# Fourier layers: one product turns a pixel block and transforms it along y; the last layer's inverse along y comes out as channels by rows

## The chip, the cores and the metric

One core of one Trainium2 chip runs the whole program in one launch. The metric is the device time of that core in microseconds, the median of three runs. Everything is float32.

## The reference, cut to what matters

The program is a chain of five parts: a small Fourier neural operator that makes 64 tokens out of each image, an attention with L1 distances, a sliced attention, a multi-query attention and a mixture of experts. Only the first part is touched:

```python
h = conv1x1(concat([x, grid]), p_w, p_b)            # 8 images, 64x64 pixels, 32 channels
for i in range(4):
    x_ft = rfft2(h)                                 # only 24 x-modes and 12 y-modes are kept
    out_ft = einsum over channels with fw[i] on the kept modes, zero elsewhere
    x1 = irfft2(out_ft)
    x1 = relu(conv1x1(x1, w1_w[i], w1_b[i]))
    h = h + conv1x1(x1, w2_w[i], w2_b[i])
h = conv1x1(relu(conv1x1(h, q1_w, q1_b)), q2_w, q2_b)
```

The kernel keeps the spectrum of `h` and never `h` itself: after each layer it transforms only the ReLU's output, mixes it by `w2` and adds it to the kept modes. What the output needs of each layer (`q1` after `w2`) is added up in PSUM as it comes (`fno_mid`).

## The kernel before, in words

`fno_stage` (L170) is one block, the first of the program; the next block starts when it has ended. TensorE fills six PSUM banks of 512 columns in turn (`bank`); VectorE ("v") and ScalarE ("a") empty them, in most steps by turns. The order is a table, `fno_steps` (L160): each step has a number of fills per layer, and each fill its owner. `fill(name, k)` (L469) waits until the fill six before has been emptied; `emptied(pe, l, n)` waits for one fill's eviction; `step_in_sbuf` (L227) waits for the last evictions of a step on both engines. The engines run the same code for layers 0 to 2 in a loop (`layers`, L292), and for layer 3, with `last` true, behind it.

One layer on TensorE (L468), with the fills of each step:

- `proj` 1, `modes` 3 (products on the kept modes), `mix1` 6 (`w1`, L499), `inv_x` 6 (inverse along x, L507), `turn_y` 8 (transposes, L514);
- `inv_y` 16 (L522): inverse along y, two products a fill, 256 moving columns each, with the constants `by` as the stationary operand. The evictions do the ReLU into `relu_u` (pixels on the partitions, 256 columns of image and channel for each of 32 blocks `xh` of 128 pixels);
- `turn_r` 16 (L537): four transposes a fill turn `relu_u` into `r_t` (channels on the partitions, pixels in the columns), a ring of eight buffers. `project(k - 2)` (L524, L528) is issued behind fill k: four products of 32 output rows side by side, from `r_t`. Layer 3 ends here;
- `fwd_y` 8 (L550): forward along y, eight products a fill with a block of `relu_u` as the stationary operand and the 48 columns of `fy` moving. Its evictions scatter into `g_y`, laid out by mode, then x and real/imaginary part;
- `turn_x` 6 (L557): four transposes a fill, each of 128 adjacent elements of `g_y`;
- `fwd_x` 4 (L563): six products of 48 moving columns a fill; `mix2` 4 (L569): one product of 288 columns a fill, added to `spec` by VectorE (`add_spectrum`, L281).

VectorE then finishes `spec` (L423, L426), and `gather` (L240) copies it by 16 DMAs on the queues of SP and ACT into `lhs`, for which the next layer's `modes` waits. The next layer's weights are loaded by one DMA on POOL's queue (L279) early in the layer before.

A float32 product is two records in the trace, each a weight load (PEld) and a pass (PE); a transpose is one.

Of the kernel before, what the change touches and what calls it, by code (L numbers as in the profile page):

```python
# [43 lines left out]
def fno_constants():  # L44
# [115 lines left out]
def fno_steps():  # L160
    steps = [("proj", 1), ("modes", 3), ("mix1", 6), ("inv_x", 6), ("turn_y", 8), ("inv_y", 16), ("turn_r", 16),
             ("fwd_y", 8), ("turn_x", 6), ("fwd_x", 4), ("mix2", 4)]
    first, owners = {}, []
    for name, n in steps:
        first[name] = len(owners)
        owners += ["v"] * n if name in ("mix2", "proj") else list("vvaava") if name == "mix1" else ["va"[k % 2] for k in range(n)]
    return first, owners


def fno_stage(nc, d, h_spatial):  # L170

# [7 lines left out]
    with ExitStack() as ctx:  # L179
# [9 lines left out]
        fy = sb("fy", [128, 48]); fx = sb("fx", [128, 48]); bx = sb("bx", [128, 128]); by = sb("by", [96, 2, 128])  # L189
        ident = sb("ident", [128, 128])  # L190
# [17 lines left out]
        g_y = t_x[:].rearrange("p g x k c -> p (g x k c)").rearrange("p (g k x c) -> p g k x c", g=2, k=MODES_Y, c=2)  # L208
# [72 lines left out]
        def add_spectrum(src, g, half, first):  # L281

            for c in range(2):
                dst = spec[:, :, 1 + c, g, 72 * half:72 * half + 72].rearrange("p h (k x) -> p k h x", k=6)
                new = src[:, c:288:2].rearrange("p (k h x) -> p k h x", k=6, h=2)
# [12 lines left out]
        def empty_banks(eng, l, me, last):  # L298
# [57 lines left out]
            for k, src in mine("fwd_x", 4):  # L356
                move(p_x[:, k // 2, 288 * (k % 2):288 * (k % 2) + 288], src[:, 0:288]).then_inc(done, 1)
            for k, src in mine("mix2", 4):
                add_spectrum(src, k // 2, k % 2, False).then_inc(done, 1)
# [24 lines left out]
        def _(v):  # L384
# [6 lines left out]
            for k in range(4):  # L391
                v.wait_ge(s_pre, k + 1)
                nc.vector.tensor_copy(img_y[:, :, 16 * k:16 * k + 16, :].rearrange("p k x c -> p x k c"),
                                      bank[0:NIMG, k, 0:384].rearrange("p (x k c) -> p x k c", x=16, c=2)).then_inc(s_pv, 1)
# [41 lines left out]
        def _(pe):  # L436
# [22 lines left out]
            for k in range(4):  # L459
                mm(bank[:, 2 + k, 0:288], lift[:, k // 2, :], img_x[:, 288 * (k % 2):288 * (k % 2) + 288], start=True, stop=True).then_inc(s_pre, 1)  # L460
# [7 lines left out]
            def layer(l, last):  # L468
# [49 lines left out]
                for k in range(16):  # L518
                    emptied(pe, l, FIRST["turn_y"] + k // 2)
                    out = fill("inv_y", k)  # L520
                    for j in range(2):
                        i = mm(out[:, 256 * j:256 * j + 256], by[:, j, :], t_y[:, k, :], start=True, stop=True)  # L522
                    i.then_inc(s_full, 1)
                def project(k):  # L524
                    emptied(pe, l, FIRST["turn_r"] + k)
# [20 lines left out]
                for k in range(8):  # L546
                    out = fill("fwd_y", k)
                    for j in range(8):
                        g, xh = k // 4, 8 * (k % 4) + j
                        i = mm(out[:, 48 * j:48 * j + 48], relu_u[:, xh, 128 * g:128 * g + 128], fy[:], start=True, stop=True)  # L550
                    i.then_inc(s_full, 1)
                step_in_sbuf(pe, l, "fwd_y", 8)
# [7 lines left out]
                for k in range(4):  # L560
# [1970 lines left out]
```

## Time and profile before

| | |
|---|---|
| median of 3 runs | 7031.52 us (7030.0 to 7037.33) |
| the profiled execution's own time | 7026.94 us |
| its span | 7025.0 us |
| mean granted TensorE clock | 0.939 of 2.4 GHz |
| PE / PEld busy | 94% / 64% |
| DVE / ACT / POOL busy | 81% / 73% / 5% |
| the Fourier part | from 0 to about 400 us |

The rows of the page that cost most belong to the L1 attention, which fills most of the span; the Fourier part is the first two and a bit of the 40 slices. The views that matter are those of a stretch: the timeline, whose rows are start, duration, engine, line, operation, count and the idle time before; and the table by windows with the granted clock.

### The profile page before, as it was taken

What the parts mean: (1) busy time and instruction counts of PE and PEld (TensorE: products, weight loads), DVE (VectorE), ACT (ScalarE), POOL (GpSimd) and SP (SyncE); (2) the same over time, 40 slices, a digit from 0 to 9 for tenths busy, and PEclk for the clock granted to TensorE, in tenths of its full rate; (3) what the DMA queues carried; (4) which work ended last, traced back from release to release, by engine and by line L of the source; (5) the groups of instructions that cost most, each with busy time, mean ns of one, the idle gap of its engine ahead of it and who ended that gap; (6) DMA issues with size and microseconds to landing.
All of it is one profiled execution on the core that took longest, in us unless ns stands there. A gap on an engine that the chain in (4) does not pass through costs nothing. (4 is left out here: it accounts for less than half of the span.)

```text
span 7025.0 us, 217286 instructions
## 1 busy us (share of the span) xinstructions
PE 6574.1 (94%) x88874; PEld 4491.9 (64%) x88874; DVE 5676.7 (81%) x7594; ACT 5133.4 (73%) x4274; POOL 347.9 (5%) x385
## 2 busy tenths in 40 slices
PE   8869999999999999999999999999999687899978
PEld 6746666666666666666666666666666465555555
DVE  3269999999999999999999999999998443555545
ACT  2149998998999899899989989998997121444431
POOL 0011111000000000000000000000000000000000
PEclk8789999999999999999999999999999555999988
DMA  2011110110111011011101101110110000000000
GB/s 64 28 34 36 42 35 26 40 39 26 36 41 38 25 38 41 25 36 41 36 26 37 43 24 35 42 39 25 37 42 21 3 0 3 14 28 14 28 32 7
DMA packets 111190, 215.05 MB, mean 31 GB/s; under 512 B 20081, under 2 KB 32732, under 8 KB 109727
## 3 DMA queue, kind: packets, MB, share of 16 engines
q1 hardware_dynamic: 106396, 188.43, 8.9%
q8 instruction: 738, 12.09, 0.7%
q0 software_dynamic: 576, 9.44, 0.4%
q10 hardware_dynamic: 3278, 3.44, 0.2%
q14 instruction: 202, 1.65, 0.1%
HBM read 175.19 MB, written 21.36 MB: 28 GB/s over the span
## 5 line engine op out<-in xcount | busy, mean ns | idle before, releaser
L1357 PE MATMUL l_score<-l_unit,l_sel 128*32 128x288 f32 x67584 | 4301.7, 408 | 64.9 <-DVE l_unit L1073 38.4
L1204 ACT ACTIVATE l_unit<-l_q,l_xdup 128x2304 f32<-128x2304 f32 x1920 | 4118.5, 2209 | 107.9 <-PE l_score L1357 71.4
L1357 PEld LDWEIGHTS l_score<-l_unit,l_sel 128*32 128x32 f32 x67584 | 2805.9, 109 | 1412.4 <-issue 340.1
L1073 DVE TENSOR_SCALAR l_unit<-l_q,l_xdup 128x2304 f32<-128x2304 f32 x2304 | 3232.6, 1411 | 61.0 <-PE l_score L1357 58.4
L1115 DVE SCALAR_TENSOR_TENSOR l_wide_acc<-l_row,l_minus_k,l_wide_acc 128x576 f32<-128x576 f32 x1512 | 1219.2, 809 | 0.0
L1994 DVE TENSOR_REDUCE mq_mx<-mq_wide 128x1 f32<-128x576 f32 (+1 forms) x320 | 240.4, 751 | 251.2 <-PE mq_wide L2163 251.1
L937 POOL TENSOR_TENSOR l_vbs<-l_vb,l_bvb 128x64 f32<-128x64 f32 x288 | 213.0, 740 | 3655.5 <-PE l_score L1381 3517.4
L1228 ACT ACTIVATE l_e<-l_e,l_vb 128x576 f32<-128x576 f32 x288 | 222.9, 774 | 180.7 <-DVE l_e L1126 166.7
L2086 ACT ACTIVATE mq_p<-mq_wide,mq_nmx 128x576 f32<-128x576 f32 (+1 forms) x320 | 233.9, 735 | 143.3 <-DVE mq_nmx L1996 142.1
L1236 ACT COPY l_at<-l_turn 128x512 f32<-128x512 f32 x288 | 167.0, 580 | 163.0 <-PE l_score L1381 142.1
L2076 ACT COPY mq_pt<-mq_turned 128x512 f32<-128x512 f32 (+1 forms) x160 | 87.0, 544 | 235.3 <-PE mq_turned L2177 235.3
L1373 PE MATMUL l_acc<-l_e,l_vbs 128*32 128x256 f32 (+1 forms) x2304 | 212.6, 406 | 3.0 <-DVE l_e L1149 3.0
L1156 DVE COPY l_at<-l_score 64x128 f32<-64x128 f32 x288 | 80.1, 278 | 160.0 <-PE l_score L1381 141.7
L1381 PEld LDWEIGHTS l_turn<-ident,l_e 128*128 128x128 f32 x1152 | 120.7, 141 | 133.7 <-issue 133.7
L2149 PE MATMUL mq_wide<-mq_keys,mq_q 64*128 64x384 f32 (+4 forms) x960 | 196.2, 488 | 9.4 <-ACT mq_p L2086 4.2
L1126 DVE TENSOR_TENSOR l_e<-l_score,l_minus_qsum 128x576 f32<-128x576 f32 x264 | 196.4, 744 | 3.2 <-PE l_score L1357 3.2
L1381 PE MATMUL l_turn<-ident,l_e 128*128 128x128 f32 x1152 | 188.9, 286 | 0.0
L1397 PEld LDWEIGHTS l_score<-l_at,l_vf 128*64 128x64 f32 x3840 | 160.0, 137 | 22.9 <-issue 22.9
L1397 PE MATMUL l_score<-l_at,l_vf 128*64 128x96 f32 x3840 | 169.0, 247 | 0.8 <-ACT l_at L1236 0.8
L2149 PEld LDWEIGHTS mq_wide<-mq_keys,mq_q 64*128 64x128 f32 (+1 forms) x960 | 98.6, 178 | 108.0 <-ACT mq_p L2086 33.7
L2177 PE MATMUL mq_turned<-ident,mq_p 128*128 128x128 f32 (+1 forms) x1280 | 158.1, 266 | 0.3 <-DVE mq_c_out L2025 0.2
L1149 DVE TENSOR_SCALAR l_e<-l_e,l_rz 128x576 f32<-128x576 f32 x288 | 149.4, 519 | 4.4
(340 smaller groups left out, 4613.1 us busy)
## 6 DMA issues: line engine op xcount, KB each, us to landing
l_row<-q_scratch SPq DMA_DIRECT2D x512, 288.0 KB
q_scratch<-l_signed_q SPq DMA_DIRECT2D x72, 144.0 KB, 4.1
fno_w_modes<-in_f_modes POOLq DMA_DIRECT2D x4, 2304.0 KB, 9.5
mq_cr<-ctx_scratch SPq DMA_DIRECT2D x8, 1152.0 KB, 5.4
ctx_scratch<-mq_c_out SPq DMA_DIRECT2D x8, 1024.0 KB, 4.3
fno_lhs<-fno_spec SPq DMA_DIRECT2D x32, 72.0 KB, 2.2
fno_lhs<-fno_spec ACTq DMA_DIRECT2D x32, 72.0 KB, 2.3
ctx_scratch<-mq_c_out SPq DMA_DIRECT2D x8, 128.0 KB, 4.2
```

What stands on the lines that cost most here:

```text
L937: nc.gpsimd.tensor_tensor(vbs[:, n_slot(t), :], vb[:, t, 0:S], bvb[:], ALU.add).then_inc(s_vbs, 1)
L1073: nc.vector.tensor_scalar(unit[:, (KEYS * p + g) % RING, :, :].rearrange("p a t -> p (a t)"), q[:].rearrange("p a t -> p (a t)"), xdup[:, ...
L1115: nc.vector.scalar_tensor_tensor(out=wide[:, a, :], in0=row[:, w % ROWS_AHEAD, :], scalar=kt[:, a, w:w + 1], in1=wide[:, a, :], op0=ALU.ma ...
L1204: nc.scalar.activation(unit[:, (KEYS * p + g) % RING, :, :].rearrange("p a t -> p (a t)"), q[:].rearrange("p a t -> p (a t)"), ACT.Relu, b ...
L1228: nc.scalar.activation(e[:, k, :], e[:, k, :], ACT.Exp, bias=vb[:, t, S:S + 1], scale=-SCALE, accum_out=z[:, k:k + 1]).then_inc(s_e, 1)
L1357: last = mm(score[32 * j:32 * j + 32, 2 * (p % 3) + half, 0:288], sel[:, j, 15 - g:47 - g], unit[:, (KEYS * p + g) % RING, j, 288 * half:2 ...
L1373: mm(acc[p0 + f:p0 + f + 32, 0:t1 - t0], vbs[:, k, f:f + 32], e[:, k, t0:t1], start=(t == 0), stop=False, tile_position=(0, p0 + f), skip_ ...
L1381: last = nc.tensor.transpose(out, e[:, k, 128 * c:128 * c + rows], ident[:])
L1397: last = mm(score[64 * h:64 * h + 64, bank, 0:KEYS * BODY], vf[:, c, 128 * hp + 64 * h:128 * hp + 64 * h + 64], at[:, :, c, rows:rows + 16 ...
L1994: nc.vector.tensor_reduce(mx[0:r, i:i + 1], wide[0:r, x:x + T], AX, ALU.max).then_inc(s_mx, 1)
L2086: nc.scalar.activation(p[0:r, n % 3, T * h:T * h + T], wide[0:r, x:x + T], ACT.Exp, bias=nmx[0:r, i:i + 1], scale=SCALE, accum_out=z[0:r, ...
L2149: mm(wide[0:r, x:y], q[half, k, hp, t0:t1], keys[half, k, x - x0[h]:y - x0[h]], start=True, stop=True, tile_position=(64 * h, 0))
```

## The change

- `fwd_y` and, in layers 0 to 2, `turn_r` are gone. In their place stands `both`, 32 fills, one for each block `xh`: two products (one for each half `g` of the 256 columns) with the block of `relu_u` as the stationary operand, and `turn_fy` moving, 176 columns, which are the identity and `fy` side by side. The first 128 columns of each result are the block turned, the last 48 its transform along y.
- Each fill of `both` is emptied by one engine in two copies: 256 columns into half a buffer of `r_t`, and 2x48 columns into `g_y`, which is now laid out by x first, with 24 numbers (real, then imaginary by mode) for each.
- `turn_x` reads `g_y` with a step: 128 elements, each 12 elements (48 bytes) behind the last. That is also why `fy`'s columns have a new order.
- `fwd_x` and `mix2` are cut into 6 fills each (four products of 48 columns; one product of 192 columns) where they were 4. The count of `fwd_x` products stays 24.
- In layer 3 `inv_y` swaps its operands: the stationary operand is a block of `t_y`, the moving one all of `by` (256 columns). It comes out as channels by pixels, so the ReLU's eviction goes straight to `r_t`; there is no turning, and `project(k - 2)` is issued behind fill k of `inv_y`.
- Before the layers, the first spectrum is also made in 6 fills of 192 columns where it was 4 of 288.

```diff
 def fno_steps():
-    steps = [("proj", 1), ("modes", 3), ("mix1", 6), ("inv_x", 6), ("turn_y", 8), ("inv_y", 16), ("turn_r", 16),
-             ("fwd_y", 8), ("turn_x", 6), ("fwd_x", 4), ("mix2", 4)]
+    steps = [("proj", 1), ("modes", 3), ("mix1", 6), ("inv_x", 6), ("turn_y", 8), ("inv_y", 16), ("both", 32),
+             ("turn_x", 6), ("fwd_x", 6), ("mix2", 6)]
...
-        ident = sb("ident", [128, 128])
+        turn_fy = sb("turn_fy", [128, 176]); ...
+        ident = turn_fy[:, 0:128]; fy = turn_fy[:, 128:176]
...
-        g_y = t_x[:].rearrange("p g x k c -> p (g x k c)").rearrange("p (g k x c) -> p g k x c", g=2, k=MODES_Y, c=2)
+        g_y = t_x[:].rearrange("p g x k c -> p (g x k c)").rearrange("p (g x n) -> p g x n", g=2, n=48)
+        g_y_by_mode = t_x[:].rearrange("p g x k c -> p (g x k c)").rearrange("p (g x k) -> p g x k", g=2, k=MODES_Y)
...
             for k, src in mine("inv_y", 16):
                 out = relu_u[:, 2 * k:2 * k + 2, :].rearrange("p a n -> p (a n)")
+                if last:
+                    out = r_t[:, k % 8, :].rearrange("p (j g n) -> p g j n", j=2, g=2)
+                    src = src.rearrange("p (g j n) -> p g j n", g=2, j=2)
...
-            for k, src in mine("turn_r", 16):
-                move(r_t[:, k % 8, :], src).then_inc(done, 1)
...
-            for k, src in mine("fwd_y", 8):
-                g, x0 = k // 4, 16 * (k % 4)
-                move(g_y[:, g, :, x0:x0 + 16, :].rearrange("p k x c -> p x k c"),
-                     src[:, 0:384].rearrange("p (x k c) -> p x k c", x=16, c=2)).then_inc(done, 1)
+            for x, src in mine("both", 32):
+                new = src[:, 0:352].rearrange("p (g n) -> p g n", g=2)
+                move(r_t[:, x // 2 % 8, 256 * (x % 2):256 * (x % 2) + 256].rearrange("p (g n) -> p g n", g=2), new[:, :, 0:128])
+                move(g_y[:, :, x, :], new[:, :, 128:176]).then_inc(done, 1)
...
                 def project(k):
-                    emptied(pe, l, FIRST["turn_r"] + k)
+                    if last:
+                        emptied(pe, l, FIRST["inv_y"] + k)
+                    else:
+                        for x in (2 * k, 2 * k + 1):
+                            emptied(pe, l, FIRST["both"] + x)
...
                 for k in range(16):
-                    emptied(pe, l, FIRST["inv_y"] + k)
-                    out = fill("turn_r", k)
-                    for j in range(4):
-                        xh, g = 2 * k + j // 2, j % 2
-                        i = nc.tensor.transpose(out[:, 128 * j:128 * j + 128], relu_u[:, xh, 128 * g:128 * g + 128], ident[:])
+                    emptied(pe, l, FIRST["turn_y"] + k // 2)
+                    out = fill("inv_y", k)
+                    for j in range(2):
+                        at = slice(256 * j, 256 * j + 256)
+                        if last:
+                            i = mm(out[:, at], t_y[:, k, 128 * j:128 * j + 128], by[:].rearrange("p j n -> p (j n)"), start=True, stop=True)
+                        else:
+                            i = mm(out[:, at], by[:, j, :], t_y[:, k, :], start=True, stop=True)
                     i.then_inc(s_full, 1)
-                    if k >= 2:
+                    if last and k >= 2:
                         project(k - 2)
+                if not last:
+                    for x in range(32):
+                        emptied(pe, l, FIRST["inv_y"] + x // 2)
+                        out = fill("both", x)
+                        for g in range(2):
+                            i = mm(out[:, 176 * g:176 * g + 176], relu_u[:, x, 128 * g:128 * g + 128], turn_fy[:], start=True, stop=True)
+                        i.then_inc(s_full, 1)
+                        if x % 2 and x >= 5:
+                            project(x // 2 - 2)
...
-                        i = nc.tensor.transpose(out[:, 128 * j:128 * j + 128], g_y[:, g, ky, :, :].rearrange("p x c -> p (x c)"), ident[:])
+                        i = nc.tensor.transpose(out[:, 128 * j:128 * j + 128], g_y_by_mode[:, g, :, ky], ident[:])
...
-                for k in range(4):
+                for k in range(6):
                     out = fill("fwd_x", k)
-                    for j in range(6):
-                        i = mm(out[:, 48 * j:48 * j + 48], g_x[:, 6 * k + j, :], fx[:], start=True, stop=True)
+                    for j in range(4):
+                        i = mm(out[:, 48 * j:48 * j + 48], g_x[:, 4 * k + j, :], fx[:], start=True, stop=True)
...
-                    mm(out[:, 0:288], w2c[:, 1, :], p_x[:, k // 2, 288 * (k % 2):288 * (k % 2) + 288], start=True, stop=True).then_inc(s_full, 1)
+                    mm(out[:, 0:192], w2c[:, 1, :], p_x[:, k // 3, 192 * (k % 3):192 * (k % 3) + 192], start=True, stop=True).then_inc(s_full, 1)
```

How the change moves instructions, at three places. In these rows a product is one line, with its output's shape and the count in a row; the REGISTER_ALU rows belong to waits.

TensorE in layers 0 to 2, where `turn_r` goes over into `fwd_y` (L537 transposes, L528 `project`, L550 `fwd_y`), before:

```order
L537 MATMUL fno_bank<-fno_ident,fno_relu_u 128x128 x4
L225 REGISTER_ALU
L528 MATMUL fno_mid<-fno_r_t,fno_proj 32x128 x4
L225 REGISTER_ALU
L528 MATMUL fno_mid<-fno_r_t,fno_proj 32x128 x4
L225 REGISTER_ALU
L528 MATMUL fno_mid<-fno_r_t,fno_proj 32x128 x4
L550 MATMUL fno_bank<-fno_fy,fno_relu_u 128x48 x48
```

and the same place in the changed kernel (L551 `both`, L530 `project`, L565 `turn_x`):

```order
L551 MATMUL fno_bank<-fno_turn_fy,fno_relu_u 128x176 x4
L228 REGISTER_ALU x2
L530 MATMUL fno_mid<-fno_r_t,fno_proj 32x128 x4
L228 REGISTER_ALU x2
L530 MATMUL fno_mid<-fno_r_t,fno_proj 32x128 x4
L228 REGISTER_ALU x2
L530 MATMUL fno_mid<-fno_r_t,fno_proj 32x128 x4
L565 MATMUL fno_bank<-fno_turn_fy,fno_t_x 128x128 x24
```

The 64 products of `fwd_y` behind the last `project` are gone; each `project` now has four products of 176 columns ahead of it where it had four transposes, and `turn_x` follows the last `project`.

VectorE in layers 0 to 2, where the evictions of `inv_y` end (L349 the ReLU, L306 the copies), in the changed kernel:

```order
L349 TENSOR_SCALAR fno_relu_u<-fno_bank 128x512
L312 REGISTER_ALU
L306 COPY fno_r_t<-fno_bank 128x256
L306 COPY fno_t_x<-fno_bank 128x2x48
L312 REGISTER_ALU
L306 COPY fno_r_t<-fno_bank 128x256
L306 COPY fno_t_x<-fno_bank 128x2x48
```

Each fill now has a pair of copies (16 pairs a layer on each of the two engines) where VectorE had 8 copies of 512 columns and then 4 of 384.

TensorE in layer 3 (L540 `inv_y`), in the changed kernel:

```order
L518 MATMUL fno_bank<-fno_turn_fy,fno_t_x 96x128 x32
L540 MATMUL fno_bank<-fno_by,fno_t_y 128x256 x6
L530 MATMUL fno_mid<-fno_r_t,fno_proj 32x128 x4
L540 MATMUL fno_bank<-fno_by,fno_t_y 128x256 x2
L530 MATMUL fno_mid<-fno_r_t,fno_proj 32x128 x4
```

`project` stands between the fills of `inv_y`, and the 64 transposes of layer 3 are gone.

## Rows read from the trace of the kernel before

**Rows 1.** The page: the span, and busy time by engine.

```profile
span 7025.0 us, 217286 instructions
...
PE 6574.1 (94%) x88874; PEld 4491.9 (64%) x88874; DVE 5676.7 (81%) x7594; ACT 5133.4 (73%) x4274; POOL 347.9 (5%) x385
```

**Rows 2.** Windows: start:end, length, busy (x instructions) by engine, clock, DMA share, GB/s.

```profile
71.90:86.66 14.76, 14.66 (x194) 9.26 (x192) 5.57 (x9) 5.30 (x9) 0.00 (x0) 1.00 0.01 2
86.66:90.00 3.34, 3.34 (x34) 3.34 (x30) 0.56 (x1) 0.00 (x0) 0.00 (x0) 1.00 0.02 5
90.00:111.03 21.03, 20.39 (x100) 20.23 (x100) 1.68 (x3) 1.95 (x4) 0.00 (x0) 0.52 0.00 0
...
116.42:122.00 5.58, 5.58 (x48) 5.58 (x49) 0.92 (x2) 0.40 (x1) 0.00 (x0) 0.96 0.00 0
...
215.00:223.40 8.40, 8.36 (x49) 8.36 (x49) 0.92 (x2) 0.40 (x1) 0.00 (x0) 0.63 0.01 2
```

**Rows 3.** Timeline, layer 0: start, duration, engine, line, what, idle before.

```profile
58.09 13.98 PE L522 MATMUL fno_bank<-fno_t_y,fno_by 96*128 96x256 f32 x64
...
71.90 1.48 PE L537 MATMUL fno_bank<-fno_ident,fno_relu_u 128*128 128x128 f32 x12
73.31 0.43 PE L528 MATMUL fno_mid<-fno_r_t,fno_proj 128*32 128x128 f32 x8
73.66 0.66 PE L537 MATMUL fno_bank<-fno_ident,fno_relu_u 128*128 128x128 f32 x4
...
74.25 0.43 PE L528 MATMUL fno_mid<-fno_r_t,fno_proj 128*32 128x128 f32 x8
...
86.66 23.73 PE L550 MATMUL fno_bank<-fno_fy,fno_relu_u 128*128 128x48 f32 x128
...
111.03 4.64 PE L557 MATMUL fno_bank<-fno_ident,fno_t_x 128*128 128x128 f32 x24 [0.65 <-ACT fno_t_x L303]
...
116.42 5.79 PE L563 MATMUL fno_bank<-fno_fx,fno_v_in 128*128 128x48 f32 x48 [0.75 <-ACT fno_v_in L303]
...
127.11 4.95 SPq L246 DMA_DIRECT2D fno_lhs<-fno_spec  x8
```

**Rows 4.** Timeline, layers 1 and 2: starts of `turn_r`, `turn_x` and the gather.

```profile
170.51 1.48 PE L537 MATMUL fno_bank<-fno_ident,fno_relu_u 128*128 128x128 f32 x12
...
209.31 4.99 PE L557 MATMUL fno_bank<-fno_ident,fno_t_x 128*128 128x128 f32 x24 [0.65 <-ACT fno_t_x L303]
...
228.99 4.97 SPq L246 DMA_DIRECT2D fno_lhs<-fno_spec  x8
...
272.70 1.48 PE L537 MATMUL fno_bank<-fno_ident,fno_relu_u 128*128 128x128 f32 x12
...
311.30 5.18 PE L557 MATMUL fno_bank<-fno_ident,fno_t_x 128*128 128x128 f32 x24 [0.65 <-ACT fno_t_x L303]
...
331.02 4.95 SPq L246 DMA_DIRECT2D fno_lhs<-fno_spec  x8
```

**Rows 5.** Two evictions by line and tile: duration ns min/median/max, first and last start.

```profile
L303 DVE COPY fno_r_t<-fno_bank x8: 691/692/693, 72.5 to 84.7; 128x512 f32<-128x512 f32 x8
...
L303 DVE COPY fno_p_x<-fno_bank x2: 457/458/458, 118.0 to 120.7; 128x288 f32<-128x288 f32 x2
```

**Rows 6.** Weight loads by line: ns min/median/max, first and last start, forms.

```profile
L528 PEld LDWEIGHTS fno_mid<-fno_r_t,fno_proj x512: 106/109/110, 73.3 to 388.9; 128*32 128x32 f32 x171
...
L499 PEld LDWEIGHTS fno_bank<-fno_w1c,fno_y_out x192: 165/166/189, 41.7 to 349.5; 128*48 128x48 f32 x192
...
L2437 PEld LDWEIGHTS me_wide<-me_g,me_w x128: 132/137/231, 6857.5 to 7005.8; 128*64 128x64 f32 x128
...
L507 PEld LDWEIGHTS fno_bank<-fno_bx,fno_v_in x48: 186/192/192, 48.0 to 53.2; 128*128 128x128 f32 x48
```

**Rows 7.** Timeline, layer 3, TensorE and the first use of `fno_mid`.

```profile
360.64 13.98 PE L522 MATMUL fno_bank<-fno_t_y,fno_by 96*128 96x256 f32 x64
...
389.35 1.27 ACT L381 ACTIVATE fno_hid<-fno_mid,fno_q1b 128x512 f32<-128x512 f32 x2 [0.55 <-PE fno_mid L528]
```

More of the change, by code:

```diff
@@ L250, in _ @@
         def _(sp):
-            for t, name in ((fy, "c_fy"), (img_pix, "f_img_pix"), (ident, "c_ident")):
-                sp.dma_start(t[:], d[name]).then_inc(s_first, 16)
+            for t, name in ((fy, "c_fy"), (img_pix[:], "f_img_pix"), (ident, "c_ident")):
+                sp.dma_start(t, d[name]).then_inc(s_first, 16)
             for t, name in loads:
@@ L279, in _, with add_spectrum @@
                 pool.dma_start(w_modes[:], d["f_modes"][bass.ds(l, 1)].rearrange("a p (m o) -> p (a m) o", o=CH)).then_inc(s_wm, 16)
-        def add_spectrum(src, g, half, first):
+        def add_spectrum(src, g, third, first):
             for c in range(2):
-                dst = spec[:, :, 1 + c, g, 72 * half:72 * half + 72].rearrange("p h (k x) -> p k h x", k=6)
-                new = src[:, c:288:2].rearrange("p (k h x) -> p k h x", k=6, h=2)
+                dst = spec[:, :, 1 + c, g, 48 * third:48 * third + 48].rearrange("p h (k x) -> p k h x", k=4)
+                new = src[:, c:192:2].rearrange("p (k h x) -> p k h x", k=4, h=2)
                 if first:
@@ L345, in empty_banks @@
                     nc.scalar.activation(out, src, ACT.Relu).then_inc(done, 1)
-            for k, src in mine("turn_r", 16):
-                move(r_t[:, k % 8, :], src).then_inc(done, 1)
             if last:
                 return
-            for k, src in mine("fwd_y", 8):
-                g, x0 = k // 4, 16 * (k % 4)
-                move(g_y[:, g, :, x0:x0 + 16, :].rearrange("p k x c -> p x k c"),
-                     src[:, 0:384].rearrange("p (x k c) -> p x k c", x=16, c=2)).then_inc(done, 1)
+            for x, src in mine("both", 32):
+                new = src[:, 0:352].rearrange("p (g n) -> p g n", g=2)
+                move(r_t[:, x // 2 % 8, 256 * (x % 2):256 * (x % 2) + 256].rearrange("p (g n) -> p g n", g=2), new[:, :, 0:128])
+                move(g_y[:, :, x, :], new[:, :, 128:176]).then_inc(done, 1)
             for k, src in mine("turn_x", 6):
                 move(g_x[:, 4 * k:4 * k + 4, :].rearrange("p t n -> p (t n)"), src).then_inc(done, 1)
[L356 to L359, printed above, removed]
+            for k, src in mine("fwd_x", 6):
+                move(p_x[:, k // 3, 192 * (k % 3):192 * (k % 3) + 192], src[:, 0:192]).then_inc(done, 1)
+            for k, src in mine("mix2", 6):
+                add_spectrum(src, k // 3, k % 3, False).then_inc(done, 1)
         @block.scalar
@@ L458, in _ @@
             pe.wait_ge(s_pv, 11)
-            for k in range(4):
-                mm(bank[:, 2 + k, 0:288], lift[:, k // 2, :], img_x[:, 288 * (k % 2):288 * (k % 2) + 288], start=True, stop=True).then_inc(s_pre, 1)
+            for k in range(6):
+                mm(bank[:, (2 + k) % 6, 0:192], lift[:, k // 3, :], img_x[:, 192 * (k % 3):192 * (k % 3) + 192], start=True, stop=True).then_inc(s_pre, 1)
             for h in range(2):
@@ L516, in layer @@
                     i.then_inc(s_full, 1)
[L518 to L523, printed above, removed]
-                def project(k):
-                    emptied(pe, l, FIRST["turn_r"] + k)
+                def project(k):
+                    if last:
[3 more added lines that the diff above has]
+                            emptied(pe, l, FIRST["both"] + x)
                     at = 128 * (k // 2 % 4)
@@ L544, in layer @@
                     return
[L546 to L552, printed above, removed]
+                step_in_sbuf(pe, l, "both", 32)
                 for k in range(6):
@@ L556, in layer @@
                         g, ky = divmod(4 * k + j, 12)
[L557 removed]
+                        i = nc.tensor.transpose(out[:, 128 * j:128 * j + 128], g_y_by_mode[:, g, :, ky], ident[:])
                     i.then_inc(s_full, 1)
                 step_in_sbuf(pe, l, "turn_x", 6)
[L560 removed]
+                for k in range(6):
                     out = fill("fwd_x", k)
[L562 to L563 removed]
+                    for j in range(4):
+                        i = mm(out[:, 48 * j:48 * j + 48], g_x[:, 4 * k + j, :], fx[:], start=True, stop=True)
                     i.then_inc(s_full, 1)
[L566 removed]
+                for k in range(6):
                     emptied(pe, l, FIRST["fwd_x"] + k)
                     out = fill("mix2", k)
[L569 removed]
+                    mm(out[:, 0:192], w2c[:, 1, :], p_x[:, k // 3, 192 * (k % 3):192 * (k % 3) + 192], start=True, stop=True).then_inc(s_full, 1)
             layers(pe, layer)
```

15 lines of the change are left out of this document (7 added, 8 removed).

## The prediction

> **What bounds the kernel now.** I read the page first: TensorE is busy 94% of the span of 7025.0 us, the other engines less [rows 1]. But an average over the program says little about the part that is edited, the first 400 us, so the next view is the timeline of one Fourier layer, and of it the starts of the steps on TensorE [rows 3]. In layer 0 `inv_y` starts at 58.09, `turn_r` at 71.90, `fwd_y` at 86.66, `turn_x` at 111.03, `fwd_x` at 116.42, and the gather at 127.11. TensorE works through all of it almost without a gap: in `turn_r` and `fwd_y` its idle time is that of single waits, while VectorE is busy 5.57 of 14.76 us, then 0.56 of 3.34 and 1.68 of 21.03 [rows 2]. So TensorE bounds these steps, and a pass saved there is time saved.
>
> The third view, the windows with the granted clock [rows 2], shows what is odd. `turn_r` runs at 1.00 (2.4 GHz), the first 3.34 us of `fwd_y` also, and the rest, 21.03 us, at 0.52: soon after TensorE has gone over to products of 48 columns, the clock falls to its lower level, 1.2 GHz, and stays there. `fwd_y` has 128 passes and takes 24.37 us, 190 ns a pass; `fwd_x`, passes of the same shape, takes 5.58 us for 48 at a clock of 0.96, 116 ns a pass [rows 2].
>
> From `turn_r`'s start to `turn_x`'s it is 39.13 us in layer 0, 38.80 in layer 1 and 38.60 in layer 2 [rows 3, 4]: 116.53 us. From there to the gather it is 16.08, 19.68 and 19.72 [rows 3, 4]: 55.48 us.
>
> **Term 1, `both` in place of `turn_r` and `fwd_y`, three times.** Per layer 64 transposes and 128 passes of 48 columns go, and 128 passes of 176 columns come. The trace has no pass of 176 columns. Its nearest neighbours: `inv_y`, 256 columns, 64 passes in 13.81 us [rows 3], 216 ns each, which is two clock ticks a column (213 ns at 2.4 GHz) and 3 ns more; and 48 columns at 116 ns, where the load of the 128 weight columns sets the pace, for the passes alone would take 40. By the first, 176 columns are 147 + 3 = 150 ns, more than 116, so the moving columns bound it and the load is hidden, as it is under `inv_y`. Bounds: 116 if the load alone set the pace, 216 as for 256 columns. I take 150: 128 x 0.150 = 19.2 us.
>
> `project` moves along. One round of `turn_r` takes 0.94 us from `project` to `project` (73.31 to 74.25) [rows 3]; its four transposes at 117 ns (12 in 1.41 us, 71.90 to 73.31) are 0.47, so a `project` costs 0.47 with the change of tile shape around it. 13 of the 16 lie between fills of `both`: 6.1 us. Behind the last fill, `project` 15 waits for its eviction. A VectorE copy costs 692 ns for 512 columns and 458 for 288 [rows 5], 1.04 ns a column and 157 fixed; 256 and 96 columns are 0.42 and 0.26, some 0.7 us for a pair. With its release and one `project` behind it the end is 1.3 us. `turn_x` waited 0.65 us for its own eviction before [rows 3]; now it doesn't, since `project` has already waited for the same one. Sum 19.2 + 6.1 + 1.3 = 26.6 us, 79.8 for three layers: **-36.7 us**.
>
> The evictions are doubled in number, which I cost at nothing: a pair takes 0.7 us, each engine has one for two fills, and TensorE needs 4 x 0.150 x 2 + 0.47 = 1.67 us for these. The cover is 1 us wide. If it were gone (pairs over 1.67 us), each excess 0.1 us would cost 16 x 0.1 x 3 = 4.8 us.
>
> Worth seeing: at the full clock the old steps would take 14.76 + 128 x 0.116 = 29.6 us, so of the 12.2 saved a layer only 3 are saved passes. The other 9 are the clock, which I expect to stay at 1.00 as it did through `turn_r`.
>
> **Term 2, from `turn_x` to the gather.** `turn_x`, 24 transposes, started at the lower clock and took 5.39 us with its end wait [rows 3]. At the full clock it would be 24 x 0.117 + 1.05 = 3.9. But its weights are now read with a step of 48 bytes. `mix1` has such a read (48 weight columns, 32 bytes apart), and its load takes 166 ns, where 32, 64 and 128 adjacent columns take 109, 137 and 190 [rows 6]; on their line 48 would be 122. The 44 ns too many are 0.9 a column, 118 for 128. I take 117 + 93 = 210 ns a transpose, since some of it should hide: 24 x 0.210 + 1.05 = 6.1 us. Bounds: 117 (free: 3.9 us) and 300 (load and pass hide nothing: 8.3 us). The Trainium skill (SBUF — State Buffer, section "Door 1: The DMA port swizzle", in its note on cachelines) has steps of up to four float32 free and a price for each further line; `mix1`'s row agrees in direction. By a page that said nothing of it, the term would be 2.2 us less a layer.
>
> `fwd_x` has 48 passes of 48 columns: 5.6 us if the clock stays up, 8.4 as in layer 1, where it fell on the way [rows 2]. It now starts at the full clock; in `fwd_y` that still held at 90.00, 3.34 us into the narrow products, and was gone for nearly all that followed, so I expect it to fall within `fwd_x` and take 7.1. `mix2`, the sum and the gather's start take 5.2 in layer 0 (the gather at 127.11, `fwd_x` ended near 121.9); the smaller fills move the same 1152 columns and change only the last add. I take 5.3. Together 18.5 a layer, 55.5 for three: **0 us** against 55.48. Bounds: 3.9 + 5.6 + 5.2 = 14.7 a layer, -11 us; 8.3 + 8.4 + 5.6 = 22.3, +11 us.
>
> The gather and the wait for it, and `modes` after it, stay. The DMA of the next layer's weights is issued early in the layer, and has over 90 us.
>
> **Term 3, layer 3.** From `inv_y` to the first use of `fno_mid` it is 28.71 us [rows 7]. The swapped products have the same sizes (128 weight columns, 256 moving): 64 x 0.216 = 13.8 us. 14 `project`s between them at 0.47 are 6.6, the last eviction and two more 1.1. Sum 21.5: **-7.2 us**.
>
> The fills before the layers move the same columns: nothing.
>
> **Sum.** -36.7 + 0 - 7.2 = -43.9 us against the profiled execution's 7026.94: 6983.0. That execution lies 4.6 us under the median of the runs, 7031.52, so the forecast for the median is **6988 us** (-0.6%). A change of under about 0.2%, 14 us, couldn't be told from none.
>
> **The rivals.**
>
> *A, the clock falls within `both`* (slower). The price: at 1.2 GHz a pass of 176 columns takes 293 ns; 128 of them are 37.5 us, the `project`s 12.3, the end 1.5: 51 a layer against 38.8, so +37; with `turn_x` and `fwd_x` at the lower clock throughout +4, and layer 3 still -7: about 7065. It decides once `both` spends 60% of its work at the lower clock: each layer then costs 0.6 x 24.8 us more than I sum, 44 in all, the whole gain. For it: the clock did fall in `fwd_y`, the step that is merged. Against it: before it fell, TensorE did nothing but products of 48 columns; through `inv_y` (256 columns) and `turn_r` (128) it held 1.00, and `both` with its 176 lies between these two. 4%.
>
> *B, the weight load hides less or more than I think.* If a pass of 176 columns ran at the load's pace, 116 ns, `both` would lose 4.3 us a layer, 13 in all: 6975. Against it: 256 columns take 216. 4%. If the load stood beside the passes, 216 ns, it would be +25: 7013, still faster. 3%.
>
> *C, the lower clock comes right after `both`.* `turn_x` is stepped transposes and a wait; if the clock falls in it, the transposes take the 0.2 us that they took before, the 48 passes of `fwd_x` 190 to 213 ns, 10 us, and term 2 is +8 to +11: 6998. For it: in `turn_x` TensorE will stand still more, for the loads and the end wait. Against it: the unstepped transposes of `turn_r`, among `project`s, held 1.00 for 14.76 us [rows 2]. The Trainium skill (TensorE: Matmul & The Clock Gate, Part 4: PE-mode transpose) says that transposes don't count as activity for the full clock; by that rule this is the case to expect. `turn_r`'s row speaks against it, though not cleanly, for products stand between. 14%.
>
> *D, the stepped read costs nothing and the clock holds:* term 2 is -11: 6977. 10%.
>
> *E, the saved passes aren't saved* because an eviction or a wait on `r_t` sets the pace of `both` at over 2.4 us for two fills: no gain in term 1, about 7024, within 0.2%. The 1 us of cover is against it. 1%.
>
> **Chances.** The forecast's own case has 64%, B 7%, C 14%, D 10%, A 4%, E 1%. All but A and E are faster by over 0.2%: 0.95; within 0.2%: 0.01; slower: 0.04. The range takes in the forecast, C, D and the faster B, and leaves out A, the slower B, E: 6974 to 7003.
>
> **What the next profile should show.** Passes of `both` 150 ns apart (0.60 us a fill), and 1.00 in the clock's column from `inv_y` to its end; `turn_x` some 26.6 us behind `both`'s start; PEld records of `turn_x` well over the 140 ns of adjacent ones; the clock down again within `fwd_x`; layer 3 from `inv_y` to `fno_hid` in 21.5 us; nothing moved behind 400 us but the start. Wrong would be: a clock under 0.9 in `both`, pairs of evictions for which TensorE waits, or a term 2 outside 14.7 to 22.3 us a layer.

## The result, and the profile after

| | before | changed |
|---|---|---|
| median | 7030.76 us (7020.88 to 7037.33, 4 runs) | 6986.69 us (6975.83 to 6992.56, 4 runs) |
| profiled execution, its own time | 7026.94 us | 6992.56 us |
| its span | 7025.0 us | 6990.9 us |
| Fourier part, up to the first use of `fno_mid` in layer 3 | 389.35 us | 342.13 us |

The ratio is 0.9937, with a 95% interval of 0.9919 to 0.9954: 44.1 us less, and 6986.69 against a forecast of 6988.

The page after, span and busy time by engine:

```profile
span 6990.9 us, 217039 instructions
...
PE 6536.5 (94%) x88634; PEld 4450.1 (64%) x88634; DVE 5678.8 (81%) x7665; ACT 5133.5 (73%) x4329; POOL 344.6 (5%) x385
```

Against [rows 1] the shares have not moved. The windows show what did (start:end, length, busy and count of PE, PEld, DVE, ACT, POOL, granted clock, DMA share, GB/s). The first three are `both`, `turn_x` and the first part of `fwd_x` in layer 0, the fourth the rest of that `fwd_x`, the fifth `fwd_x` of layer 1, and the last is layer 3 from `inv_y` to `fno_hid`:

```profile
71.38:98.79 27.41, 27.38 (x258) 21.56 (x256) 9.44 (x33) 8.81 (x33) 0.00 (x0) 1.00 0.01 1
98.79:102.85 4.06, 3.31 (x29) 3.12 (x25) 2.08 (x3) 1.76 (x3) 0.00 (x0) 1.00 0.00 0
102.85:106.00 3.15, 3.15 (x23) 3.15 (x24) 0.36 (x1) 0.32 (x1) 0.00 (x0) 0.80 0.02 5
106.00:111.41 5.41, 5.41 (x28) 5.41 (x27) 0.71 (x2) 0.32 (x1) 0.00 (x0) 0.50 0.00 0
...
191.94:197.70 5.76, 5.76 (x48) 5.76 (x49) 1.07 (x3) 0.64 (x2) 0.00 (x0) 0.93 0.01 3
...
319.77:342.13 22.36, 22.18 (x194) 13.48 (x192) 5.99 (x9) 5.36 (x10) 0.00 (x0) 1.00 0.01 1
```

The 21.03 us at a clock of 0.52 [rows 2] are gone. `both` holds 1.00 from end to end, `turn_x` too, and the clock falls inside `fwd_x`. The timeline gives the steps' starts (start, duration, engine, line, what, count):

```profile
71.38 3.75 PE L551 MATMUL fno_bank<-fno_turn_fy,fno_relu_u 128*128 128x176 f32 x24
...
75.41 1.46 PE L551 MATMUL fno_bank<-fno_turn_fy,fno_relu_u 128*128 128x176 f32 x8
...
77.16 1.46 PE L551 MATMUL fno_bank<-fno_turn_fy,fno_relu_u 128*128 128x176 f32 x8
...
98.79 3.31 PE L565 MATMUL fno_bank<-fno_turn_fy,fno_t_x 128*128 128x128 f32 x24
...
102.85 8.76 PE L571 MATMUL fno_bank<-fno_fx,fno_v_in 128*128 128x48 f32 x48 [0.75 <-ACT fno_v_in L306]
...
111.41 3.95 PE L577 MATMUL fno_bank<-fno_p_x,fno_w2c 128*128 128x192 f32 x12
...
187.88 3.31 PE L565 MATMUL fno_bank<-fno_turn_fy,fno_t_x 128*128 128x128 f32 x24
```

and these are the gathers (queue of SP) and the first use of `fno_mid` in layer 3:

```profile
116.69 5.00 SPq L249 DMA_DIRECT2D fno_lhs<-fno_spec  x8
...
202.53 5.80 SPq L249 DMA_DIRECT2D fno_lhs<-fno_spec  x8
...
290.41 4.96 SPq L249 DMA_DIRECT2D fno_lhs<-fno_spec  x8
...
342.13 1.26 ACT L385 ACTIVATE fno_hid<-fno_mid,fno_q1b 128x512 f32<-128x512 f32 x2 [0.55 <-PE fno_mid L530]
```

Set against [rows 3, 4, 7], by the differences of starts:

| term | before, layers 0/1/2 | predicted | after | change |
|---|---|---|---|---|
| 1: start of `turn_r` or `both` to `turn_x` | 39.13 / 38.80 / 38.60 | 26.6 each | 27.41 / 27.41 / 27.42 | -34.3 (predicted -36.7) |
| 2: `turn_x` to the gather | 16.08 / 19.68 / 19.72 | 18.5 each | 17.90 / 14.65 / 16.22 | -6.7 (predicted 0) |
| 3: layer 3, `inv_y` to `fno_hid` | 28.71 | 21.5 | 22.36 | -6.35 (predicted -7.2) |

Layer 0 is the only one with a dearer term 2 than before: there `fwd_x` had run at 0.96 [rows 2], and now fell to 0.50 for 5.41 of its 8.56 us. With +0.1 us elsewhere the Fourier part ends 47.2 us earlier, 389.35 to 342.13. In this profiled execution the time saved is only 34.4 us, since what follows took 6648.8 us (span less 342.13) where it took 6635.65 before. That stage has no changed instruction, and its length in the eight other traces of this study (6633.9, 6634.4, 6635.3, 6636.5, 6638.1, 6638.6, 6638.7 and 6641.8 us) says that the 13 us belong to this one execution.

### The profile page after: what moved, and what is told of

Same layout as the page of the kernel before. It is cut to its first block and busy times, and to the rows that moved or that the text cites. A ratio compares the mean times of both kernels' runs of the same rounds, so it can differ in the third digit from the quotient of the medians.

```text
span 6990.9 us, 217039 instructions
## 1 busy us (share of the span) xinstructions
PE 6536.5 (94%) x88634; PEld 4450.1 (64%) x88634; DVE 5678.8 (81%) x7665; ACT 5133.5 (73%) x4329; POOL 344.6 (5%) x385
## 3 DMA queue, kind: packets, MB, share of 16 engines
q8 instruction: 743, 12.17, 0.7%
```

## The experiments

The question: is the gain the clock, as the prediction says, or the passes saved by joining two products? And what do the sizes of the terms rest on?

**1. Only the clock.** The kernel before, with the matrix of `fwd_y` padded by 80 columns of zeros, so that each product has 128 columns and overwrites its neighbour's padding. Nothing is joined, nothing saved.

```diff
-        "c_fy": fy.reshape(128, 48).astype(f32),
+        "c_fy": np.concatenate([fy.reshape(128, 48), np.zeros((128, 80))], 1).astype(f32),
...
-                        i = mm(out[:, 48 * j:48 * j + 48], relu_u[:, xh, 128 * g:128 * g + 128], fy[:], start=True, stop=True)
+                        i = mm(out[:, 48 * j:48 * j + 128], relu_u[:, xh, 128 * g:128 * g + 128], fy[:], start=True, stop=True)
```

> The kernel before; only fwd_y's products are widened from 48 to 128 moving columns, by 80 columns of zeros, and overlap in the bank, so that each next product overwrites the zeros of the last. 128 passes stay 128 passes. Theory (most of the change's gain in layers 0 to 2 is the clock, which falls among the products of 48 columns): a pass stays at 117 ns, the clock at 1.00, and fwd_y takes 15.0 us instead of 24.1; turn_x starts at the full clock and takes 3.9 us instead of 5.4 to 5.9. Together some 32 us less than before, 6999 us. Rival (the gain is saved passes and transposes, and fwd_y is slow for another reason): no gain, or a loss, because each pass moves 128 columns instead of 48: at the lower clock 213 ns as before, 7031.

Measured: 6991.12 us median (6987.3 to 6995.74, 4 runs) against 7027.27 (7 runs), ratio 0.9948 (0.9931 to 0.9964). Windows of `fwd_y`, `turn_x` and `fwd_x` in layer 0:

```profile
85.99:101.19 15.20, 14.55 (x132) 14.37 (x129) 2.24 (x4) 1.97 (x4) 0.00 (x0) 1.00 0.00 1
101.19:104.78 3.59, 2.84 (x24) 2.61 (x25) 2.08 (x3) 1.76 (x3) 0.00 (x0) 1.00 0.02 5
104.78:111.28 6.50, 6.50 (x48) 6.50 (x49) 0.92 (x2) 0.40 (x1) 0.00 (x0) 0.82 0.00 0
```

`fwd_y` went from 24.37 us to 15.20 by moving more columns: 2.7 times the columns, at 1.00 throughout. `turn_r` and `fwd_y` together are 29.96 us, where the prediction had 29.6 "at the full clock". Padding alone is worth 36 us (32 were expected): 26.6 of them are `fwd_y` (9.2, 8.8 and 8.6 in the three layers) and 6.3 `turn_x`. The clock was indeed the larger part, and the rival, no gain or a loss, fell. The second row is a second finding: `turn_x`, here with adjacent weights, takes 3.59 us where it took 5.39, since it starts at the full clock.

**2. What joining is worth.** The changed kernel, but each block of `both` has its transpose and its product of 48 columns apart, into the same places.

```diff
-                            i = mm(out[:, 176 * g:176 * g + 176], relu_u[:, x, 128 * g:128 * g + 128], turn_fy[:], start=True, stop=True)
+                            nc.tensor.transpose(out[:, 176 * g:176 * g + 128], relu_u[:, x, 128 * g:128 * g + 128], ident[:])
+                            i = mm(out[:, 176 * g + 128:176 * g + 176], relu_u[:, x, 128 * g:128 * g + 128], fy[:], start=True, stop=True)
```

> The changed kernel; in both, each product of 176 columns is taken apart again into a transpose (128 columns, one pass) and a product with fy (48 columns, two passes), in the same bank and order. Theory (the clock holds as long as wider work stands among the products of 48 columns; joining them saves passes only a little): three passes at 117 ns for each 128x128 block instead of two at 150, 351 ns against 300; 64 of them are 3.3 us a layer more, 10 in all: both takes 30.7 us at a clock of 1.00. Rival (joining is what keeps the clock): the clock falls within both, as in fwd_y before, and both takes up to 55 us a layer, 80 us more in all.

Measured: 6978.86 us, one execution. The clock held, as the theory had it, so the rival fell; the price went the other way, 1.7 us a layer cheaper where 3.3 dearer was expected. The window of `both` in layer 0, then blocks of it on TensorE's timeline:

```profile
71.54:97.26 25.72, 25.69 (x322) 21.89 (x320) 9.45 (x33) 8.81 (x33) 0.00 (x0) 1.00 0.01 2
```

```profile
71.81 0.29 PE L551 MATMUL fno_bank<-fno_turn_fy,fno_relu_u 128*128 128x128 f32 x1
71.94 0.32 PE L552 MATMUL fno_bank<-fno_turn_fy,fno_relu_u 128*128 128x48 f32 x2
72.09 0.29 PE L551 MATMUL fno_bank<-fno_turn_fy,fno_relu_u 128*128 128x128 f32 x1
72.22 0.32 PE L552 MATMUL fno_bank<-fno_turn_fy,fno_relu_u 128*128 128x48 f32 x2
...
74.66 0.29 PE L551 MATMUL fno_bank<-fno_turn_fy,fno_relu_u 128*128 128x128 f32 x1
```

25.72 us in each of the three layers, where the joined form takes 27.41. A block (one transpose, two passes of 48) starts every 285 ns (10 in 2.85 us, 71.81 to 74.66), where the joined block, two passes of 176, takes 299. By the counts of the rows a product has two passes and a transpose one, so that the joined form moves the 128 columns of the transpose twice. The merge as such costs 1.7 us a layer, and it isn't needed for the clock: with three passes in a block the clock stays at 1.00, though two of the three are the 48 columns at which `fwd_y` fell. Between them now stand transposes, and after every second fill a `project`; which of the two holds the clock wasn't taken apart.

**3. The price of the stepped weights.** The changed kernel, but the evictions scatter the 48 modes, so that `turn_x` reads adjacent weights.

```diff
-                move(g_y[:, :, x, :], new[:, :, 128:176]).then_inc(done, 1)
+                move(g_y[:, :, :, x, :].rearrange("p g k q -> p g q k"), new[:, :, 128:176].rearrange("p g (q k) -> p g q k", q=4)).then_inc(done, 1)
...
-                        i = nc.tensor.transpose(out[:, 128 * j:128 * j + 128], g_y_by_mode[:, g, :, ky], ident[:])
+                        i = nc.tensor.transpose(out[:, 128 * j:128 * j + 128], g_y[:, g, ky, :, :].rearrange("p x q -> p (x q)"), ident[:])
```

> The changed kernel; the evictions of both scatter the 48 columns by mode, as before the change, so that turn_x reads 128 adjacent elements. Measured in the changed kernel: transposes 131 ns apart with a PEld record of 223 ns, where I had 210 ns. Theory: the stepped read costs what is left over the 108 to 117 ns of adjacent ones, 0.3 to 0.6 us a layer, 1 to 2 us in all, and the scattered copy costs no more than the other (245 ns). Rival: the scatter makes the copy of 96 columns longer (by over 50 ns), which only shows in the end wait of both.

Measured: 6980.32 us, one execution. `turn_x` to `fwd_x` is 3.59 us against 4.06: 19 ns a transpose, not the 93 of the prediction. The whole Fourier part isn't shorter for it: `fno_hid` starts at 343.4 here and at 342.13 in the changed kernel, because `fwd_x` to the gather happened to take 2.7 us more over the three layers. The weight load of the same transposes, in the changed kernel and in the experiment:

```profile
L565 PEld LDWEIGHTS fno_bank<-fno_turn_fy,fno_t_x x72: 202/223/228, 98.8 to 277.1; 128*128 128x128 f32 x72
...
L564 PEld LDWEIGHTS fno_bank<-fno_turn_fy,fno_t_x x72: 137/141/143, 98.9 to 276.3; 128*128 128x128 f32 x72
```

The record of the load is 82 ns longer with the step (223 for 141), and only 19 of them are lost time. The copies of the modes pay for the adjacent layout on their engines; first the changed kernel:

```profile
L306 DVE COPY fno_t_x<-fno_bank x21: 245/247/798, 48.6 to 139.5; 128x96 f32<-128x96 f32 x16, 128x512 f32<-128x512 f32 x5
...
L306 DVE COPY fno_r_t<-fno_bank x16: 423/424/425, 72.2 to 97.3; 128x256 f32<-128x256 f32 x16
...
L306 ACT COPY fno_r_t<-fno_bank x16: 372/372/372, 72.8 to 97.9; 128x256 f32<-128x256 f32 x16
L306 ACT COPY fno_t_x<-fno_bank x20: 245/245/797, 49.5 to 138.6; 128x96 f32<-128x96 f32 x16, 128x512 f32<-128x512 f32 x4
```

and the same copies in the experiment (ns min/median/max, first and last start):

```profile
L305 DVE COPY fno_t_x<-fno_bank x16: 312/316/331, 72.6 to 97.7; 128x96 f32<-128x96 f32 x16
...
L305 ACT COPY fno_t_x<-fno_bank x16: 327/330/334, 73.1 to 98.2; 128x96 f32<-128x96 f32 x16
```

The scattered copies are 70 to 85 ns dearer, where the theory had them no dearer: here the rival (over 50 ns) came true. `both` took 27.50 for 27.41: the cover for evictions is wide, as the prediction had it.

**4. Layer 3 alone.** The kernel before, with only the swapped `inv_y` and its `project`s in the last layer.

```diff
+                        if last:
+                            i = mm(out[:, at], t_y[:, k, 128 * j:128 * j + 128], by[:].rearrange("p j n -> p (j n)"), start=True, stop=True)
+                        else:
+                            i = mm(out[:, at], by[:, j, :], t_y[:, k, :], start=True, stop=True)
                     i.then_inc(s_full, 1)
+                    if last and k >= 2:
+                        project(k - 2)
-                for k in range(16):
+                for k in range(0 if last else 16):
```

> The kernel before with the change's layer 3 alone: swapped operands in inv_y and project between its fills. Theory (the terms are additive): from inv_y of layer 3 to the first use of fno_mid 22.4 us as in the changed kernel, 28.7 before, so 6.4 us less, and layers 0 to 2 as before to 0.5 us. Rival (layer 3's gain needs the shorter layers before it, as by a clock that is already up): less than 3 us.

Measured: 7015.6 us, one execution. Layer 3's `inv_y`, and `fno_hid`:

```profile
357.65 2.76 PE L535 MATMUL fno_bank<-fno_by,fno_t_y 96*128 96x256 f32 x12
```

```profile
380.01 1.26 ACT L384 ACTIVATE fno_hid<-fno_mid,fno_q1b 128x512 f32<-128x512 f32 x2 [0.55 <-PE fno_mid L525]
```

22.36 us, as in the changed kernel to the hundredth: the term stands by itself. The other half of the expectation, layers 0 to 2 as before to 0.5 us, failed: layer 3's `inv_y` starts 3.0 us earlier than before (357.65 for 360.64), with the same code ahead of it. `turn_r` and `fwd_y` of layer 0 take 38.82 for 39.13, and from `turn_x` to the gather the three layers take 51.66 us for 55.48: `fwd_x` took 8.40, 5.60 and 5.72 us here and 5.59, 8.36 and 8.16 before. So where the clock falls in `fwd_x` differs from execution to execution, by 3 us and more in all.

**5. The clock in `fwd_x`.** If zeros hold the clock in `fwd_y`, they should in the step where it falls now. The changed kernel, with `fx` padded to 128 columns.

```diff
-                        i = mm(out[:, 48 * j:48 * j + 48], g_x[:, 4 * k + j, :], fx[:], start=True, stop=True)
+                        i = mm(out[:, 48 * j:48 * j + 128], g_x[:, 4 * k + j, :], fx[:], start=True, stop=True)
```

> The changed kernel; fwd_x's products are widened from 48 to 128 moving columns by zeros, overlapping in the bank, as fwd_y's were in the run e1_wide_fwd_y. Theory (the clock still falls among fwd_x's products of 48 columns, and takes mix2 with it): from the start of fwd_x to the gather it took 13.8, 10.6 and 12.2 us in the changed kernel's three layers; with the clock at 1.00 fwd_x takes 48 x 0.117 = 5.6 us, mix2 2.5 and the end 1.2, 9.4 a layer, 8 to 9 us less in all: 6978. Rival (the clock falls there anyway, with the waits around turn_x): passes of 128 columns at the lower clock, 213 ns, the same time or up to 5 us more.

Measured: 6971.78 us median (6965.35 to 6974.9, 4 runs) against 7028.52 (9 runs), ratio 0.9919 (0.9904 to 0.9934). A window within `fwd_x` and the start of `mix2`, layer 0:

```profile
102.90:108.50 5.60, 5.60 (x51) 5.60 (x51) 1.07 (x3) 0.86 (x3) 0.00 (x0) 1.00 0.01 3
```

From `fwd_x` to the gather it is 8.93 us in all three layers, where the changed kernel has 13.84, 10.59 and 12.16. Not only the size but the scatter is gone. 9.4 us a layer and 6978 were expected; against experiment 8, the changed kernel on the same chip, it is 10 us less.

**6. `project` in pairs.** The changed kernel has a `project` after every second fill; here two after every fourth.

```diff
-                        if x % 2 and x >= 5:
+                        if x % 4 == 3 and x >= 7:
+                            project(x // 2 - 3)
                             project(x // 2 - 2)
```

> The changed kernel; project is issued two by two, behind every fourth fill of both, instead of one by one behind every second. In the changed kernel two fills and a project take 1.75 us, where 8 passes are 1.20 and project's eight records 0.36: 0.19 is left over. Theory (0.19 is the price of the turn from full products to products of 32 output rows): 6 of 13 turns go, both takes 27.4 - 1.2 = 26.2 us. Rival (it is a price of each project, or of its waits): both stays at 27.4.

Measured: 6970.76 us, one execution. TensorE's timeline in `both`:

```profile
75.55 0.64 PE L530 MATMUL fno_mid<-fno_r_t,fno_proj 128*32 128x128 f32 x16
76.12 2.65 PE L551 MATMUL fno_bank<-fno_turn_fy,fno_relu_u 128*128 128x176 f32 x16
78.71 0.64 PE L530 MATMUL fno_mid<-fno_r_t,fno_proj 128*32 128x128 f32 x16
...
94.50 1.10 PE L530 MATMUL fno_mid<-fno_r_t,fno_proj 128*32 128x128 f32 x32
95.53 3.31 PE L566 MATMUL fno_bank<-fno_turn_fy,fno_t_x 128*128 128x128 f32 x24
```

and the end of `both` in the changed kernel:

```profile
97.76 1.10 PE L530 MATMUL fno_mid<-fno_r_t,fno_proj 128*32 128x128 f32 x24
98.79 3.31 PE L565 MATMUL fno_bank<-fno_turn_fy,fno_t_x 128*128 128x128 f32 x24
```

`both` takes 24.85 us where it took 27.41. A round of four fills and two `project`s is 3.16 us (75.55 to 78.71), of which 16 passes at 149.6 ns are 2.39: 0.77 for two, 0.38 each, against 0.55 alone (a round of 1.747 us less 8 x 0.1496). Thirteen single `project`s between fills were 7.15 us; six pairs are 4.6, and the thirteenth is the fourth of the group at the end, which takes 1.03 us with four as with three. That is the 2.56 us. The theory was right in kind and expected 1.2 us, less than half: it took a `project`'s own work for 0.36 us, but a second one behind the first adds only 0.21, so that going over to `project` and back costs about 0.34 us (0.55 less 0.21) and not 0.19.

**7. All four together:** apart, adjacent, padded `fx`, pairs (the edits of 2, 3, 5 and 6).

> The changed kernel with four edits: transpose and fy product apart (e2_apart), adjacent reads in turn_x (e3_adjacent), fwd_x widened to 128 columns (e5_wide_fwd_x) and project in pairs (e6_project_pairs). If they add up: both 25.7 - 0.8 = 24.9 us where it was 27.4, turn_x 3.6 for 4.1, fwd_x to gather 9.4 a layer for 12.2 on average; 2.5 + 0.5 + 2.8 = 5.8 a layer, 17 in all: 6970 us. Rival: the gains overlap, because in both the loads of the weights, not the passes, then set the pace, and the clock falls with it: over 6980.

Measured: 6962.61 us median (6958.16 to 6969.58, 4 runs), ratio 0.9907 (0.9892 to 0.9922). `both` 23.76, `turn_x` 3.60, `fwd_x` to the gather 8.92 us in layer 0; `fno_hid` at 323.47. `fwd_x` and `mix2` on TensorE's timeline:

```profile
97.66 5.62 PE L572 MATMUL fno_bank<-fno_fx,fno_v_in 128*128 128x128 f32 x48 [0.75 <-ACT fno_v_in L305]
103.11 2.12 PE L578 MATMUL fno_bank<-fno_p_x,fno_w2c 128*128 128x192 f32 x12
```

It is the fastest version of the study, 66 us under the kernel before and 19 under experiment 8, the changed kernel on the same chip. The rival (over 6980) fell. The expectation was 24.9 us for `both` and 6970 in all; it had paired `project`s at 0.8 us, and they are worth 2.56 (experiment 6). By experiments 2 and 6 `both` would be 27.41 - 1.69 - 2.56 = 23.2 us, so the two add but for 0.6. `mix2`, 3.95 us at the lower clock above, takes 2.12 here.

**8. The changed kernel once more,** beside 5 to 7 on the same chip.

> The changed kernel once more, as it is. In its profiled execution the Fourier part ended 47.2 us earlier than before, but the whole only 34.1 us: the stages behind it took 13 us longer. Theory (that is scatter from one execution to the next, since their code is the same): the median of five lies 44 to 47 us under that of before, and the stages behind take the time that they took before, to some 8 us either way. Rival (something that the change leaves behind, such as where in the clock's rhythm the next stages start, costs them 13 us each time): again 10 us or more longer behind the Fourier part, median gain 34.

Measured: 6981.84 us median (6978.86 to 6993.12, 5 runs), ratio 0.9936 (0.9923 to 0.995). `both` is 27.41 again; `fwd_x` to the gather 11.47, 12.22 and 10.59 us. So that stretch scatters by some 3 us from layer to layer and run to run, by where the clock falls. The median lies 46.7 us under that of before (7028.52), within the theory's 44 to 47, and the stages behind the Fourier part took 6641.8 us, 6 more than before: within the theory's 8 us, and under the rival's 10.

Together (us; one profiled execution each; `both` and the others in layer 0, "to `fwd_x`" is from the start of `turn_x`, "start" is the start of `fno_hid`):

| kernel | `turn_r` and `fwd_y`, or `both` | to `fwd_x` | `fwd_x` to gather | start |
|---|---|---|---|---|
| before | 39.13 | 5.39 | 10.69 | 389.35 |
| 1, padded `fwd_y` | 29.96 | 3.59 | 12.11 | 353.80 |
| changed | 27.41 | 4.06 | 13.84 | 342.13 |
| 8, changed once more | 27.41 | 4.06 | 11.47 | 338.4 |
| 2, apart | 25.72 | 4.05 | 13.46 | 338.57 |
| 3, adjacent | 27.50 | 3.59 | 13.17 | 343.4 |
| 4, layer 3 alone | 38.82 | 5.71 | 13.95 | 380.01 |
| 5, padded `fwd_x` | 27.41 | 4.06 | 8.93 | 333.88 |
| 6, pairs | 24.85 | 4.05 | 12.17 | 332.64 |
| 7, all four | 23.76 | 3.60 | 8.92 | 323.47 |

## Why the prediction was right, point by point

**What bounds the kernel.** Right. In `both` TensorE is busy 27.38 of 27.41 us, and every microsecond that a step lost is gone from the start of what follows.

**Term 1, the pass.** Right: 24 passes in a row take 3.75 us here and 32 take 4.94 in experiment 6, 1.19 for 8 or 149 ns each; 150 was predicted. That the moving columns set the pace and not the load's 116 ns settles rival B in both directions.

**Term 1, `project`.** The size was off: 0.47 us predicted, 0.55 measured. 13 of them are 1.0 us a layer too few; the term missed by 0.8 (27.41 for 26.6), since what stands behind the last fill was 0.2 cheaper. The price was read in `turn_r`, between transposes, and in `both` the neighbours are pairs of passes.

**Term 1, the clock.** Right, and shown by experiment 1: 1.00 in `both`, and 8.6 to 9.2 us a layer by padding alone, where the prediction gave the clock 9 and saved passes 3. The second number is right only as a difference of two schedules. Experiment 2 shows that the joining itself is no saving: apart, in the same order, is 1.7 us a layer faster. In layer 0, where 11.7 us are saved, 9.2 are the clock and 2.5 (29.96 to 27.41) are the new order; without the joined product that order gives 4.2 (29.96 to 25.72). A block in two walks is a transpose at 117 ns and two passes at 114 (14.55 us busy over 128, experiment 1), 345 in all; in one walk, apart, it is 285. That the load of one kind lies under the pass of the other would explain this, but no run took it apart. Why `both` apart holds the clock and `fwd_y` did not is shown only so far: the transposes between the narrow passes, and the `project`s, are what differs.

**The evictions.** Right at nothing: a pair takes 0.67 us on VectorE and 0.62 on ScalarE (424 + 247, 372 + 245), 0.7 was predicted, and 80 ns more on each of them left `both` within 0.1 us.

**Term 2.** This is the step that failed by most, and what failed in it is the overlap. The stepped weights were priced at 93 ns a transpose, from a row of another size and step [rows 6], and cost 19, though the load's record did grow by 82 ns (141 to 223, experiment 3): the prediction let 25 of its 118 ns hide under the transposes, and of the 82 measured 63 do. `turn_x` with its end wait took 4.06 us where 6.1 stood; the lower bound was 3.9. That is 6.1 of the 6.7 us. `fwd_x` was right on average (8.56, 5.77 and 6.65, mean 7.0, for 7.1), but with luck, for its mean was 6.2 in experiment 8, and with the old code 7.4 before and 6.6 in experiment 4. The rest was right too (5.28, 4.82 and 5.51 for 5.3). The Trainium skill (SBUF — State Buffer, section "Door 1: The DMA port swizzle", in its note on cachelines) makes such a step dearer than an adjacent one. By that note the trace agrees in sign, and the size is 17% of a transpose here (131 ns for 112); the load's record grew by 58% (223 ns for 141).

**Term 3.** Right in kind, 6.35 for 7.2 us; what was mis-sized is `project` again. Its rounds in layer 3:

```profile
322.81 1.13 PE L540 MATMUL fno_bank<-fno_by,fno_t_y 96*128 96x256 f32 x4
...
339.81 1.13 PE L540 MATMUL fno_bank<-fno_by,fno_t_y 96*128 96x256 f32 x4
```

A round of one fill and one `project` is 1.417 us (12 of them from 322.81 to 339.81); less four passes at 0.216 it is 0.55 for `project`, not 0.47. 13 of them between fills are 1.1 us, and what stands behind the last fill was 0.2 cheaper.

**Rival C,** the lower clock right after `both`, had 14% and fell. `turn_x` is 24 transposes and a wait of 0.75 us, and its window reads 1.00; `fwd_x` then began high and fell by itself, among products of 48 columns, here in layer 0:

```profile
102.85:103.85 1.00, 1.00 (x9) 1.00 (x10) 0.00 (x0) 0.00 (x0) 0.00 (x0) 1.00 0.00 0
...
104.85:105.85 1.00, 1.00 (x6) 1.00 (x6) 0.00 (x0) 0.32 (x1) 0.00 (x0) 0.50 0.00 0
```

The Trainium skill (TensorE: Matmul & The Clock Gate, Part 4: PE-mode transpose) has transposes not count as activity for the full clock; by that rule `turn_x` should have been lowered or `fwd_x` have begun low. No run here shows either: in experiment 1 `turn_x` also reads 1.00 with adjacent weights. Whether a longer run of transposes alone would lower the clock was not tried.

**Rival A** fell with the clock's 1.00, **E** with the pairs of evictions that nobody waits for, and **D** came halfway: the stepped read nearly free, but the clock did not hold in `fwd_x`. Experiment 5 shows what the clock's half of D would have given: 9.8 us more.

**The sum.** -43.9 predicted, -47.2 in the Fourier part of the profiled execution, -44.1 by the medians. The terms missed by +2.4, -6.7 and +0.85, which cancel in part (+ is dearer than predicted, - is cheaper); that the median came out within 1.3 us of the forecast is partly luck. The 3 us between the last two numbers lie within the scatter of runs.

## What to carry to other kernels

Read the granted clock of each stretch before counting passes: a step of narrow products can be dear because the clock falls in it, and then moving more columns, by padding with zeros or by standing wider work between the narrow (transposes and `project`s here), is faster than moving fewer. When two products are joined, price both queues of TensorE: what is joined pays the dearer pass for all of its columns. And every change between tiles of full and of 32 rows has a price of its own, so group the small products.

## What the runs showed that was not expected

- A transpose and a product of 48 columns apart take 285 ns a block; one product of 176 columns takes 299.
- 80 columns of zeros a product bring a step from 24.37 to 15.20 us, since the clock stays at 1.00 (0.52 before): from 190 ns a pass to 119, the wait at the step's end spread over its 128 passes.
- Two `project`s together cost 0.77 us, two apart 1.10, and one more in the group at the end of `both` nothing that shows.
- The same code took 51.66 or 55.48 us from `turn_x` to the gather over three layers (experiment 4 and before), by where the clock fell in `fwd_x`; padded, the stretch takes the same time in every layer.
- Weights at a step of 48 bytes cost a transpose 19 ns, where 48 weight columns at a step of 32 bytes had their load record 44 ns longer [rows 6]. The transpose's own load record grew by 82 ns: a longer record is not time lost while passes lie over it.
